# Spreading the weights' quantization steps over the last pair of heads

## The edit

The steps are dealt out over all 48 units that are not diagonal (`UNITS - TB` = 64 - 16), in the same order, in place of one step in each of the first 27. The `slot`-th such unit now gets the steps from `slot * 27 // 48` up to `(slot + 1) * 27 // 48`, which is none or one.

```diff
                             left = n - diag_count(n)
                             if left == 0:
                                 dve.wait_ge(s["score"], up_to(this.times(UNITS)))
-                            if left < len(weights):
-                                weigh(dve, g, d, *weights[left])
+                            spread = lambda slot: slot * len(weights) // (UNITS - TB)
+                            for step in weights[spread(left):spread(left + 1)]:
+                                weigh(dve, g, d, *step)
```

## What the kernel has to compute

```python
scores = jnp.einsum('bqhd,bkhd->bhqk', q, k) * scale      # B 2, T 2048, H 16, hd 16
scores = scores * jnp.exp(-alpha * lag)
attn = jax.nn.softmax(scores, axis=-1)
out = jnp.einsum('bhqk,bkhd->bqhd', attn, v).reshape(B, T, D)
x = layernorm(x + out @ Wo.T + bo)
...
def fp4_quant_dequant(x):                                 # blocks of 16 along the last dim
    scale = jnp.maximum(jnp.max(jnp.abs(xb), -1, keepdims=True) / 6.0, 1e-12)
    idx = jnp.searchsorted(_MID, jnp.abs(xb / scale))
    return _GRID[idx] * jnp.sign(xb / scale) * scale
fp4_linear = lambda x, w: fp4_quant_dequant(x) @ fp4_quant_dequant(w).T
h = jax.nn.silu(fp4_linear(x, w_gate)) * fp4_linear(x, w_up)     # I = 704, H = 256
x = layernorm(x + fp4_linear(h, w_down))
```

## Baseline

| | |
|---|---|
| median of 3 runs | 3270.46 us (3261.81 to 3272.51) |
| the profiled execution | 3266.49 us, span 3264.7 us |
| TensorE busy | 3013.0 us (92%) |
| VectorE busy | 2388.6 us (73%) |
| ScalarE busy | 1819.0 us (56%) |
| GpSimd busy | 1439.0 us (44%) |
| last pair, first diagonal copy to last | 1687.77 to 1772.17 us |
| first sum of the dense stage on VectorE | 1790.64 us |

### Profiler output for the unedited kernel

How to read it: one execution, slowest core, us unless ns; L and a number is a source line. 1 busy time by engine, 2 the same in 40 slices (tenths; PEclk the granted TensorE clock), 3 DMA queues, 4 the chain that set the end, 5 groups by cost and what they waited for, 6 DMA issues and landing times. The chain is left out here.

```text
span 3264.7 us, 66372 instructions
## 1 busy us (share of the span) xinstructions
PE 3013.0 (92%) x23108; PEld 1703.6 (52%) x23109; DVE 2388.6 (73%) x6480; ACT 1819.0 (56%) x2257; POOL 1439.0 (44%) x737
## 2 busy tenths in 40 slices
PE   4689999999999999999987899989999959999997
PEld 2233333333333333333332566556767748999996
DVE  5689999999999999999975799835655654333334
ACT  5236888888888888888886445432233223111112
POOL 3347788787878778787864000000011131111110
PEclk8788999999999999999999899989999979999999
DMA  5875434224443332344520111030000016555555
GB/s 139 197 205 117 95 84 83 75 56 91 97 94 88 81 76 69 76 97 95 99 69 4 39 27 31 1 104 2 15 18 20 20 68 193 179 183 184 179 180 203
DMA packets 201715, 304.67 MB, mean 93 GB/s; under 512 B 86208, under 2 KB 150560, under 8 KB 199264
## 3 DMA queue, kind: packets, MB, share of 16 engines
q1 hardware_dynamic: 192224, 277.73, 32.9%
q0 software_dynamic: 7632, 22.16, 1.9%
q10 hardware_dynamic: 1584, 1.21, 0.1%
HBM read 238.91 MB, written 62.13 MB: 92 GB/s over the span
## 5 line engine op out<-in xcount | busy, mean ns | idle before, releaser
L904 DVE CUSTOM_DVE_ANT_0 ps_r<-ps_r,toep 128x512 f32<-128x512 f32 x1894 | 1252.4, 716 | 70.1 <-PE ps_r L833 30.4
L1009 ACT ACTIVATE prob<-ps_s,csc 128x1024 f32<-128x1024 f32 x768 | 831.4, 1118 | 165.7 <-PE ps_s L857 143.5
L963 POOL TENSOR_TENSOR tb<-tb,toep 128x1024 f32<-128x1024 f32 x240 | 568.8, 2370 | 263.8 <-ACT tb L999 224.1
L833 PE MATMUL ps_r<-w 96*128 96x512 bf16 x1894 | 646.8, 383 | 8.2 <-DVE mp L904 4.1
L966 POOL TENSOR_TENSOR tb<-tb,mb 128x1024 f32<-128x1024 f32 x256 | 613.4, 2396 | 62.6 <-DVE tb L917 43.8
L873 PE MATMUL ps_o<-prob,vp 128*32 128x256 f32 x8192 | 549.8, 386 | 1.2 <-ACT prob L1006 0.9
L833 PEld LDWEIGHTS ps_r<-w 96*128 96x128 bf16 x1894 | 181.5, 96 | 403.4 <-DVE mp L904 256.6
L873 PEld LDWEIGHTS ps_o<-prob,vp 128*32 128x32 f32 x8192 | 214.0, 109 | 271.2 <-issue 178.4
L1837 POOL DMA_INDIRECT slots_scratch<-l_xh,l_place x64 | 63.3, 989 | 619.1 <-PE ps_lr L1863 385.2
L857 PE MATMUL ps_s<-p 120*128 120x512 bf16 (+1 forms) x1024 | 304.6, 381 | 29.2 <-DVE tb L917 17.3
L857 PE MATMUL ps_s<-w 120*128 120x512 bf16 (+1 forms) x1024 | 306.5, 381 | 10.3 <-ACT tb L999 9.2
(11 more groups left out here) (328 smaller groups left out, 3685.3 us busy)
## 6 DMA issues: line engine op xcount, KB each, us to landing
moe_w<-in_W_dram SPq DMA_DIRECT2D x71, 1024.0 KB, 5.3
w<-scr_scratch SPq DMA_DIRECT2D x176, 192.0 KB
mb<-mrow_scratch SPq DMA_DIRECT2D x16, 2048.0 KB, 7.8
scr_scratch<-part SPq DMA_DIRECT2D x64, 384.0 KB, 7.2
p<-scr_scratch SPq DMA_DIRECT2D x112, 192.0 KB
w<-scr_scratch SPq DMA_DIRECT2D x80, 128.0 KB
moe_pt<-slots_scratch SPq DMA_DIRECT2D x72, 132.0 KB, 2.1
vscr_scratch<-vsb SPq DMA_DIRECT2D x8, 1024.0 KB, 9.5
```

The lines of the kernel that those rows point to most:

```text
L833: pe.matmul(ps_r[:, bank, :], buf[:, hh, 0, qt * P:(qt + 1) * P], buf[:, hh, 1, kc * CH:(kc + 1) * CH], start=True, stop=True)\
L904: dve.tensor_tensor_reduce(ps_r[:, bank, :], ps_r[:, bank, :], toep[:, col:col + CH], 1.0, -3.0e38, ALU.mult, ALU.max, mp[:, whose.par, hh ...
L963: pool.tensor_tensor(tb[:, k % DIAGS], tb[:, k % DIAGS], toep[:, col:col + CH].unsqueeze(1) .broadcast_to([P, 2, CH]), ALU.mult).then_inc( ...
L1009: act.activation(prob[:, n % RING], ps_s[:, mine % 2], ACT.Exp, scale=csc[:, qb * TB + kb:qb * TB + kb + 1]).then_inc(s["exp"], 1)
```

## Forecast, written ahead of the run

VectorE was taken to bound 36 of the last pair's 64 units, ScalarE and TensorE the rest. Of 14.3 us to be had, 4.5 would not return, leaving about 10 us: 3260.5 us, range 3254 to 3268.

## Measured

Change in run time: -0.26%.

The kernel after the change takes 3255.75 us (median of 14 runs, 3251.63 to 3261.69) against 3263.19 us for the kernel before in 14 runs beside it (3256.04 to 3273.34). The ratio is 0.9974, with a 95% interval of 0.9963 to 0.9985: about 8.5 us faster (0.0026 x 3263.19), between 4.9 and 12.1.

What follows compares the result with a forecast made beforehand.

Steps and rivals of the forecast that it cites:

- VectorE bound the crowded units: Last pair: VectorE, with diagonal copies and 27 steps, bounds 36 of 64 units; TensorE idles 17.3 us for the copies.
- The most to be had: Last pair, first to last diagonal copy: 59 units take 84.4 us, 70.1 without steps, so at most 14.3 us.
- What does not come back: Last pair: 4.5 us of the possible 14.3 stay lost, to gaps between copies and to exponentials held back.
- some seven crowded gaps: Gaps between diagonal copies with too long a pair of steps, or only three units: 0.6 us each, 4 us.
- exponentials that wait for GpSimd: GpSimd's additions, slow in the whole last pair, hold back a few exponentials, perhaps 0.5 us.
- a slow step: A quantization step on VectorE taken as 3.68 us, too long for the 3.5 us left between copies.
- The end of the pair: The last step ends soon after the last diagonal copy, before the weights are turned; the dense stage starts about 10 us earlier.
- The other side: Long steps delay copies and additions in every block, cancelling the gain: 3271 us, or 3275; within 0.3% 0.45, slower 0.05.

## Review

### Why the prediction was right, and which of its terms were off

The prediction was 3260.5 us, 10 us below the 3270.46 us of the first three runs; measured were 3255.75 us, inside the range of 3254 to 3268, and a ratio of 0.9974, 8.5 us (4.9 to 12.1). The gain of 0.26% is on the side of "within 0.3%", which had a chance of 0.45 against 0.50 for more, and the interval, 0.15 to 0.37%, reaches to both sides. Part of the distance is the reference: in 14 runs beside the change the kernel before took 3263.19 us. Its three first runs lay high, and that was luck for the range: the forecast gain of 10 us, taken from 3263.19, gives 3253.2, just below it.

The traces, one of each kernel, agree elsewhere only to a few us: over the five kernels traced the first diagonal copy of the last pair began at 1685.85 to 1687.77 us, and what follows the first sum of the dense stage took 1472.3 to 1478.4 us. So the terms are judged on the stretch between these two marks. It took 102.87 us before and 91.82 after the change, a gain of 11.05 us.

**VectorE bound the crowded units.** Right, and the main cause of the outcome: the long quantization steps stood ahead of the diagonal copies in VectorE's program order, copies came late, and TensorE idled 17.3 us for them in the last pair. With the steps spread it idles 6.2, and the stretch is shorter by about the difference. With the steps cut to 16 of 1408 columns (narrow steps, as they are called from here on), but left in the first 27 units that are not diagonal, the idle time was 1.5 us and the kernel took 3247.91 us against 3262.19; with narrow steps at the change's places it was 0.7 us, and 3251.76 us. With full steps crowded into the last 27 units in place of the first the time was that of before (ratio 0.9996, 0.9984 to 1.0008).

**The most to be had.** Said to be 14.3 us, from the first to the last diagonal copy, with every unit at the mean of a block without steps (70.1 us). With narrow steps these copies lie 68.9 us apart, against 84.40 before, so 15.5 us were to be had. The mean of a block was the wrong price for a part of one: the 59 units are three blocks and 11 units, and in those 11 the block's longest gap, five units and 6.8 us between copies, does not occur.

**What does not come back.** Said to be 4.5 us: 4 us for some seven crowded gaps and 0.5 us for exponentials that wait for GpSimd. From copy to copy the change stays 4.7 us above the narrow steps (73.52 - 68.85), so the sum held, but by luck, as its parts did not. Gap by gap, against narrow steps at the same places, five gaps lose 0.9 to 2.7 us, 7.6 together, the worst being 7.12 us where narrow steps give 4.41; the other ten together give 3.0 back. And no exponential waited for GpSimd (idle 0.0 us before the 16 diagonal ones), though its additions grew from a mean of 2847 to 2923 ns.

The prediction also took 3.68 us for the length of a slow step. It is that of a step held up by one of GpSimd's additions: the same instruction takes 1.62 us later in the pair of the kernel before.

```profile
1738.06 1.62 DVE L1201 SCALAR_TENSOR_TENSOR w<-w 128x1408 f32<-128x1408 f32 x1
```

In four of the five gaps a step was held up so: 2.35 and 3.67 us, say, for two steps that take 1.6 each elsewhere. It happened in gaps that lost nothing, too. All 27 steps together took 48.7 us after the change and 45.0 before (sums of their groups); at the shortest time that each kind of step shows in the two traces they would take about 32 us, an estimate. So over a quarter of VectorE's time in the steps went into waiting for additions, before and after; some 4 us of it after the change lie behind the last copy. How much of the 4.7 us is this waiting, and how much the steps' own length, is not shown: narrow steps wait for additions as well (they take 19.7 us at the change's places, for an estimated 4.3 alone), but no kernel ran full steps without additions beside them.

**The end of the pair.** The prediction had the last step end soon after the last diagonal copy. It ended some 10 us after that copy began, beside GpSimd's last addition of the pair and its first two of the dense stage, and VectorE's reciprocal of the pair's last row sums followed it without a pause. Nothing was lost, since the reciprocal began 10.09 us after the last copy began, against 10.19 us with narrow steps; but nothing was left either. With the steps crowded into the last 27 units, four of them stood behind the last copy, and the reciprocal began after 13.04 us.

**The other side.** That long steps in every block would cost the blocks that ran free what the first ones gain did not happen. Before the change no step stood behind the 11th of the 16 diagonal copies. From that copy to the last one the pair now takes 25.58 us in place of 23.41, a loss of 2.2 us; from the first copy to the 11th it takes 47.94 in place of 60.99, a gain of 13.1.

### What to carry to other kernels

When filler work shares an in-order engine with a copy that another engine waits for, what counts is the work between two such copies, not the total: compare it with the time that the gap has when it is empty. Price what is left over from the longest pairs of fillers in the shortest gaps, with the durations they have beside the other engines, and look at what stands behind the last filler. Shrinking the filler to almost nothing in the same place gives the floor, and so says roughly how much a better placing can still bring: here 4.7 us.

### What the runs showed of the hardware

Most kinds of step were held up when they met one of GpSimd's additions, however short the step was. Two timelines of the kernel with steps of 16 columns in place of 1408, in the first 27 units that are not diagonal, VectorE's and GpSimd's:

```profile
1705.64 0.17 DVE L1195 TENSOR_TENSOR w<-w 128x16 f32<-128x16 f32 x1
1705.84 2.36 DVE L1197 TENSOR_SCALAR w<-w 128x16 int32<-128x16 int32 x1
1708.12 1.21 DVE L917 TENSOR_TENSOR tb<-ps_s,toep 128x1024 f32<-128x1024 f32 x1
...
1718.06 2.37 DVE L1195 TENSOR_TENSOR w<-w 128x16 f32<-128x16 f32 x1
1720.46 0.17 DVE L1197 TENSOR_SCALAR w<-w 128x16 int32<-128x16 int32 x1
```

```profile
1705.81 2.37 POOL L966 TENSOR_TENSOR tb<-tb,mb 128x1024 f32<-128x1024 f32 x1 [4.41 <-DVE tb L917]
...
1718.03 2.37 POOL L966 TENSOR_TENSOR tb<-tb,mb 128x1024 f32<-128x1024 f32 x1 [2.37 <-DVE tb L917]
```

A step of 16 columns that takes 0.17 us alone takes 2.36 or 2.37 when it starts 0.03 us behind an addition, and ends with it. It also works the other way: in the kernel after the change, at full width, a step took 3.67 us in place of 1.6 and an addition 3.67 in place of 2.37. It looks like taking turns for whole instructions, not like sharing. The max reduction over the weights (one input) was not held up: after the change it ran beside an addition all three times and took 1.60 or 1.61 us, and on 16 columns it took 0.16 us alone and 0.17 beside an addition. Nor was the diagonal copy, with one input in PSUM: 1.21 to 1.23 us, beside additions or not.

The Trainium skill, page "SBUF — State Buffer", section "Who interferes with whom", says that VectorE and GpSimd share a port pair, that a VectorE instruction with two SBUF inputs or in a two-port mode and a GpSimd instruction that reads SBUF hold it in turn for a whole instruction, and that a reduction does not contend on trn2. The trace agrees: 2.37 us against 0.17 for a step, and 0.17 against 0.16 for the reduction on 16 columns.
